# Separate waits for Wq and Wk, and two early loads ahead of the scale transposition, in a retention and gated-MLP layer on eight cores

## The edit

In the first stage all eight loads of Wq are issued before the eight of Wk, and each weight has its own semaphore. TensorE waits for Wq ahead of the first transposition and for Wk ahead of the first k projection. In the second stage the loads of `ogl` for steps 0 and 1 are issued before the transposing DMA and the 20 small transfers, which follow in the loop at `m == 2`. The computation is the same.

```diff
+        qk_b = [G.sWG0.n, G.sWG1.n]
+
         @blk.gpsimd
         def _(g):
             for k in range(KC):
                 g.dma_start(out=wq_sb[:, k * D:(k + 1) * D],
-                            in_=G.wq_d[k * 128:(k + 1) * 128, :]).then_inc(sWQK.h, 16)
+                            in_=G.wq_d[k * 128:(k + 1) * 128, :]
+                            ).then_inc(G.sWG0.h, 16)
+                G.sWG0.n += 16
+            for k in range(KC):
                 g.dma_start(out=wk_sb[:, k * D:(k + 1) * D],
-                            in_=G.wk_d[k * 128:(k + 1) * 128, :]).then_inc(sWQK.h, 16)
-            sWQK.n += 16 * 2 * KC
+                            in_=G.wk_d[k * 128:(k + 1) * 128, :]
+                            ).then_inc(G.sWG1.h, 16)
+                G.sWG1.n += 16
...
                 if h == 0:
-                    WG(te, sWQK.h, wl0 + 16 * 2 * KC)
+                    WG(te, G.sWG0.h, qk_b[0] + 16 * KC)
                 WG(te, sS.h, b["st"])
                 grp = 0
                 for wsb in (wq_sb, wk_sb):
+                    if h == 0 and wsb is wk_sb:
+                        WG(te, G.sWG1.h, qk_b[1] + 16 * KC)
                     for n in range(4):
...
                 @blk.sync
                 def _(sy):
-                    WG(sy, G.sOT.h, o0 + 1)
-                    sy.dma_start_transpose(out=rTf[:, :],
-                                           in_=rrb[:, :]).then_inc(sTg.h, 16)
...
+                    def r_chor():
+                        WG(sy, G.sOT.h, o0 + 1)
+                        sy.dma_start_transpose(out=rTf[:, :],
+                                               in_=rrb[:, :]).then_inc(sTg.h, 16)
+                        sTg.n += 16
+                        WG(sy, sTd.h, td0 + 1)
+                        for mm in range(NCH):
+                            sy.dma_start(out=sel_sb[mm:mm + 1,
+                                                    mm * 128:(mm + 1) * 128],
+                                         in_=ones_sb[0:1, 0:128]
+                                         ).then_inc(sWO2.h, 16)
+                        sWO2.n += 16 * NCH
+                        WG(sy, sTg.h, tg0 + 16)
+                        for hh in range(H):
+                            sy.dma_start(out=rT_sb[0:16, hh * 128:(hh + 1) * 128],
+                                         in_=rTf[hh * NCH:(hh + 1) * NCH, 0:128]
+                                         ).then_inc(sWO2.h, 16)
+                        sWO2.n += 16 * H
+
                     for m in range(NCH + 2):
+                        if m == 2:
+                            r_chor()
                         if m < NCH:
                             WG(sy, sTwo.h, two0 + m - 1)
```

## The computation

```python
def reference(x, Wq, Wk, Wv, Wg, Wo, gn_weight, w_gate, w_up, w_down):
    # x: (16, 2048, 1024) f32; H = 4 heads, key 256, value 512 per head
    xn = layernorm(x)
    # retention branch
    q, k = rotary(xn @ Wq), rotary(xn @ Wk)          # q scaled by 256 ** -0.5
    v = xn @ Wv
    gamma = 1 - 2 ** (-5 - arange(4))
    # causal linear attention with decay gamma per head, in chunks:
    #   o = (q k^T * D) v + (q * cross_q) S ;  S = gamma**C * S + (k * cross_k)^T v
    o = chunk_retention(q, k, v, gamma)
    o = o * rsqrt(mean(o * o, -1) + 1e-5) * gn_weight  # per head
    s = (o * silu(xn @ Wg)) @ Wo
    # MLP branch, int32 weights scaled by 1/127
    h = silu(xn @ w_gate.T / 127) * (xn @ w_up.T / 127)
    g = silu(h @ w_down.T / 127)
    return x + s * g
```

## The kernel as it stood

| | |
|---|---|
| timed runs | 2895.8 us and 3204.1 us (median 3049.95) |
| the profiled execution's own time | 2870.18 us |
| its span, slowest core (core 1) | 2868.6 us |
| spans of the eight cores | 2849.1 to 2868.6 us |
| mean granted TensorE clock | 0.900 to 0.908 of full |
| TensorE matmul busy | 2304.2 us, 80% of the span |
| VectorE / ScalarE / GpSimd busy | 29% / 27% / 15% |
| DMA traffic of the core | 202.16 MB, mean 70 GB/s |

### One profiled run, no edit

How to read it: one execution, slowest core, us unless ns; L and a number is a source line. 1 busy time by engine, 2 the same in 40 slices (tenths; PEclk the granted TensorE clock), 3 DMA queues, 4 the chain that set the end, 5 groups by cost and what they waited for, 6 DMA issues and landing times. The chain is left out here.

```text
span 2868.6 us, 32692 instructions; the slowest of 8 cores (2849.1 to 2868.6 us)
## 1 busy us (share of the span) xinstructions
PE 2304.2 (80%) x10736; PEld 1032.0 (36%) x10736; DVE 830.5 (29%) x1989; ACT 768.2 (27%) x1532; POOL 442.8 (15%) x564
## 2 busy tenths in 40 slices
PE   0596969696389999999916879696962999999998
PEld 0243424243134444444403334342421434444444
DVE  3424233333132112111244252423332321122112
ACT  2434343434101111111034343434340111101111
POOL 2012030302300220121020111203023002201210
PEclk9798969798689999999957889796976999999999
DMA  9211020200863774575380201102009537746743
GB/s 178 67 15 46 2 58 1 53 7 19 139 137 103 74 74 96 110 74 52 118 183 30 34 26 28 33 3 57 1 23 159 136 90 73 74 104 102 74 52 118
DMA packets 296914, 202.16 MB, mean 70 GB/s; under 512 B 212144, under 2 KB 261424, under 8 KB 296624
## 3 DMA queue, kind: packets, MB, share of 16 engines
q0 software_dynamic: 234240, 96.50, 29.3%
q1 hardware_dynamic: 62512, 103.59, 11.5%
HBM read 254.45 MB, written 41.94 MB: 103 GB/s over the span
## 5 line engine op out<-in xcount | busy, mean ns | idle before, releaser
L918 PE MATMUL P<-xnT,wgu 128*128 128x512 bf16 x1536 | 351.9, 383 | 32.1 <-DMA wgu<-fuw 23.3
L929 PE MATMUL P<-xnT,wgu 128*128 128x512 bf16 x1536 | 347.2, 379 | 0.0
L945 PE MATMUL P<-wd_sb,hT 128*128 128x512 bf16 x1536 | 332.2, 379 | 6.7 <-DVE hT L974 6.7
L974 DVE TENSOR_TENSOR hT<-sg_sc,P 128x1024 bf16<-128x1024 bf16 x96 | 117.3, 1221 | 603.9 <-PE P L929 603.9
L824 PE MATMUL P<-wo_sb,ogl 128*128 128x512 bf16 x1024 | 240.5, 396 | 58.9 <-DVE ogl L845 56.9
L957 ACT ACTIVATE sg_sc<-P 128x1024 bf16<-128x1024 f32 x96 | 98.4, 1025 | 570.5 <-PE P L918 570.4
L618 DVE SCALAR_TENSOR_TENSOR S<-S,U_ps 128x512 bf16<-128x512 bf16 x240 | 154.2, 684 | 285.8 <-PE U_ps L589 285.8
L895 POOL DMA_DIRECT2D wgu<-fgw x92 | 80.5, 875 | 999.3 <-PE P L929 999.3
L918 PEld LDWEIGHTS P<-xnT,wgu 128*128 128x128 bf16 x1536 | 146.9, 98 | 230.4 <-issue 67.5
L391 POOL TENSOR_TENSOR og_sb<-o_win,ggb 128x512 bf16<-128x512 bf16 x128 | 147.8, 1165 | 490.1 <-ACT o_win L661 490.1
L454 PE MATMUL U_ps<-wv_sb,xnT 128*128 128x512 bf16 x1024 | 222.3, 379 | 0.0
(11 more groups left out here) (92 smaller groups left out, 2241.5 us busy)
## 6 DMA issues: line engine op xcount, KB each, us to landing
wgu<-fgw POOLq DMA_DIRECT2D x96, 256.0 KB, 4.9
wgu<-fuw POOLq DMA_DIRECT2D x96, 256.0 KB, 5.5
ln_x<-x SPq DMA_DIRECT2D x32, 512.0 KB, 10.5
og_spill<-og_st SPq DMA_DIRECT2D x128, 128.0 KB, 1.7
ogl<-og_spill SPq DMA_DIRECT2D x128, 128.0 KB, 2.6
xc_sb<-x SPq DMA_DIRECT2D x32, 512.0 KB, 4.4
out<-o_sb SPq DMA_DIRECT2D x32, 512.0 KB, 5.7
wd_sb<-fdw POOLq DMA_DIRECT2D x48, 256.0 KB, 41.9
```

Source lines behind the costliest of these rows:

```text
L918: ins = te.matmul(fgps[:, n * 512:(n + 1) * 512], wgu[:, par * 1024 + k * 128: par * 1024 + (k + 1) * 128], G.xnT[:, k * T + tok0 + n * 51 ...
L929: ins = te.matmul(fups[:, n * 512:(n + 1) * 512], wgu[:, 2048 + par * 1024 + k * 128: 2048 + par * 1024 + (k + 1) * 128], G.xnT[:, k * T + ...
L945: ins = te.matmul(ps[:, n * 512:(n + 1) * 512], hT[:, k * 1024 + mc * 128:k * 1024 + (mc + 1) * 128], wd_sb[:, k * D + n * 512:k * D + (n ...
L974: ins = v.tensor_mul(out=hT[:, m * 1024:(m + 1) * 1024], in0=sg_sc[:, (m % 2) * 1024:(m % 2 + 1) * 1024], in1=fups[:, :])
```

## Measured

The edit hardly moved the run time (-0.35%).

The changed kernel takes 0.9965 of the time of the kernel before, 95% interval 0.9951 to 0.998: about 10 us less. The predicted 2870 us lay 8 us above the measured median, inside its range; the gain was forecast as 13 us from a base of 2883 us.

The account below looks back on a forecast made before the run. TensorE was taken to idle behind transfers at two places of each sequence; 3 us at the start plus 10 at the output projection, 13 off 2883, gave 2870 us, 8 times in 10 between 2845 and 2898.

Parts of the forecast that it names:

- a base of 2883 us: Time before the change, taken as the middle of the profiled execution (2870.2) and the lower timed run (2895.8).
- The total: Whole kernel: 3 us at the start plus 10 us at the output projection, 13 us off 2883, giving 2870 us.
- One to two us for each sequence at the start: First transposition: eviction begins at 57.0 instead of 60.1 us, most given back; 1 to 2 us per sequence, 3 for both.
- the next window: After the first transposition: its squares wait for x at 76.68 us with only 0.9 us idle, giving back most of 3 us.
- Five us for each sequence at the output projection: VectorE's first multiplication moves from 764.8 to about 760 us, the broadcast from 755.8 to about 759; 10 us for both sequences.
- some 60 us of idle time at each of the two places: Start of each sequence and output projection: TensorE idles behind transfers, some 60 us of a 2868.6 us span each.
- The later steps' loads move along: Output projection: later steps' loads are issued when TensorE ends a step, so they move with the earlier start; no separate size.
- The way to the other side: Early `ogl` loads compete with Wo's, 20 small transfers queue behind, broadcast 10 us later per sequence, start gains nothing: 2895 us.

## Looking back

### Why the prediction was right, and where it wasn't

**The outcome and its cause.** The kernel became 10 us faster (ratio 0.9965) because TensorE waits less at two places of each sequence: ahead of the layer norm's transpositions, and at the start of the output projection. Summed over both sequences and averaged over the eight cores, TensorE's waits at the transpositions were 166.9 us before and 163.5 and 161.0 us in two profiles of the changed kernel; its waits in the output projection for the broadcast and for VectorE were 114.1 us before and 108.3 and 106.6 us after. Together that is 9.2 and 13.4 us. Each part was also measured alone: the early `ogl` loads saved 7.2 us of mean core span, the separate Wq wait (the split) 8.6 us, and the whole change 14.3 us beside the kernel before on one chip.

**The total, right, in part by luck.** The forecast was 13 us less and within 2%; measured were 10 us of the slowest core's time. The start was forecast at 3 us and brought 8.6 alone, the projection at 10 and brought 7.2, and these errors offset each other. The base was 12 us too high (2883 us, against a measured median of 2870.6), so the 2870 us named for the changed kernel are what the kernel before takes. The metric is the slowest of eight cores, and that is where a part of the gain stays: the average core gained 14.3 us, the slowest 10.9, as the cores lie further apart (standard deviation 8.6 us instead of 5.9). The prediction was made from one core and didn't consider it. Why they spread is not settled; either part alone left the standard deviation at 6.7 us, against 6.4 before on that chip.

**"One to two us for each sequence at the start": right that most is given back, wrong in the reason.** The prediction read that the eviction could begin 3 us sooner, at the end of ScalarE's squares of tiles 4 to 7. This was core 1's figure; the median core had 4.3 us there, and the first q projection starts 5.0 us sooner (69.0 to 64.0). It said that most would be given back at the next window, whose squares wait for tiles of x, since the load of tile 8 hangs on tile 4's normalization and not on the transposition. The wait for x came as forecast, and the first k projection starts 0 and 4.2 us sooner in two profiles (132.9 before, 133.0 and 128.7 after). But the loads of tiles 8 to 11 were issued 1.5 to 3.8 us sooner in the first of these profiles (medians of the cores) and landed only 0.5 to 0.6 us sooner, after 14 to 16 us each; in the second they landed 3.8 to 4.4 us sooner, after 10 to 13. It was their time under way that held the squares back, not the moment at which they could be issued. This was shown by delaying head 0's Wv and Wg loads in kernels with and without the split. The DMA engines' share from 55 to 70 us was 0.42 instead of the changed kernel's 0.98, the tiles of x were issued at most 0.4 us sooner than with the split alone but landed after 4 to 6 us, their squares no longer waited, and with the split the first k projection started 5.1 and 5.4 us sooner than without it, instead of 0.9 and 2.2. The Trainium skill says on its page "DMA: Bandwidth & Descriptors", in the section on queues, rings and completion order, that each DMA engine takes turns, packet by packet, between the queues that have work for it. The trace agrees in that the tiles of x, on SyncE's queue, are slowed by weights that were issued on GpSimd's (10 to 16 us to land with Wv and Wg beside them, 4 to 6 without); it doesn't show the turns.

**The size of this term, too small.** The split alone saved 8.6 us of mean core span where 3 were forecast for both sequences. Only 3 of them are seen at the k projections (0.9 and 2.2). In its profile there are besides 2.2 us less of TensorE's wait for VectorE and 3.9 us less of its wait for the MLP's weights, but the latter wait ranges from 13.7 to 20.9 us between profiles of kernels that share that stage, and the kernel before with late Wv and Wg loads, which has no split, reads 14.2. What the split has to do with the other 5 to 6 us stays open.

**"Five us for each sequence at the output projection", right in mechanism, too large.** The first Wo matmul starts 3.0 and 3.5 us sooner after the end of the retention in the two sequences (38.8 to 35.8, and 38.8 to 35.3), the stage as a whole is 2.7 and 4.9 us shorter. The prediction had spoken of some 60 us of idle time at each of the two places, but here it was 28.2 and 11.6, 40 us in all. Two terms were mis-sized. The broadcast moved back by 4.1 us and not by 3.2. Only the issues had been counted, but the transposing DMA, issued 2.7 us later, also took longer with the eight loads in front of it: 14.4 us to land instead of 7.4 by the medians of the cores. Its landing then released the transfers of `rT`, which had followed the 16 small ones at once before. And the wait that the early loads take away was read from the slowest core, with 12.6 us from the broadcast to the first Wo matmul, where the median of the eight is 11.5. On the ordering the section on queues, rings and completion order of the Trainium skill's page "DMA: Bandwidth & Descriptors" states that on each DMA engine the descriptors of an issuing queue are consumed in ring order. The trace agrees: the transposing DMA landed 1.7 us behind the last of the eight loads in front of it, and in the kernel with only the early `ogl` loads the 0.2 KB transfers took 10.8 us to land, against 6.1 without the loads.

**"The later steps' loads move along", right for the whole change, but no law.** In the changed kernel step 2's loads were issued 3.0 us sooner (44.8 instead of 47.8 us after the end of the retention) and landed 2.7 us sooner, and the stage ended 2.7 us sooner. With just step 0's four loads in front, the broadcast was 0.9 us late, the first Wo matmul 6.3 us sooner than before, and step 2's loads landed 6.0 us sooner. But step 4's, issued 6.4 us sooner, landed only 3.8 us sooner, and the stage kept 3.2 us in the first sequence and 5.8 in the second.

**The way to the other side** (broadcast 10 us late, 2895 us) did not happen: its mechanism is there, at 4 us instead of 10, and the gain outweighs it. Its price does not follow from its own terms either: a broadcast 10 us later puts VectorE's first multiplication at about 767 us, 2 us behind the 764.83 of before, so 4 us for both sequences and not 12.

### What to carry to other kernels

The wait that named one transfer was not the only one at its point: splitting it gained only up to the next condition, the squares of tiles 4 to 7. How much of it lasts depended on the room that the DMA engines had at that time; holding back loads that are not needed yet (Wv and Wg here) turned 3 us into 10 at the k projections of both sequences together. Before saying that a transfer hangs on what issues it, compare its time from issue to landing with an undisturbed one: 14 us against 5 was the sign here. Loads put in front of a small, latency-bound chain on the same queue cost their issues only beyond the time in which the issuer waited anyway (0.3 us for four, 2.7 for eight), and in addition delayed the landing of the chain's transfers: with eight it showed, with four hardly. Where the metric is the slowest core, read all cores: one core misled the size of a wait by 1.1 us, and the slowest kept 10.9 of 14.3 us.

### What was unexpected of the hardware

- The same kernel ran 7.2 us apart in mean core span on two chips (2854.7 and 2861.9 us), as much as a single part of this change is worth.
- The 0.2 KB transfers and the transposing one landed after 10.8 and 15.4 us with eight 128 KB loads in front of them, and after 5.9 and 9.7 us with four, hardly more than with none (6.1 and 9.1). These are of the slowest cores; by the medians of all eight the transposing one landed after 14.6, 9.2 and 7.4 us, each time 2.1 us behind the last load in front of it where there was one.
- Two profiles of one kernel had the first k projection at 133.0 and 128.7 us, with cores between 124.1 and 136.0 us: how early tiles of x arrive under a full queue differs by core and by execution (tile 8 landed at 73.0 and 69.2 us, medians of the cores).
